# Two attention layers on one core: the second queries projected four slots earlier, the first queries stacked by GpSimd, projections by channel half, and another prologue

## The chip, the core and the metric

The kernel runs on one core of a Trainium2 chip. The metric is the device time of one execution in microseconds (us), the median of the runs. The engines are TensorE (PE in the profile, PEld for its weight loads), VectorE (DVE), ScalarE (ACT), GpSimd (POOL) and SyncE (SP, which here issues every DMA).

## The reference

An input x of 16 images, each 256 channels by 1024 positions, passes two attention layers, all in float32.

```
layer 0:  qkv = x^T Wp^T + bp, 4 heads of width 64
          a = softmax(q k^T / 8) v, for each head;  x1 = a Wo^T + bo + x
layer 1:  h = group_norm(x1), 8 groups;  q, k, v = qkv_w h, one head of width 256
          out = x1 + proj_w (v softmax(q^T k / 16)^T) + proj_b
```

## The kernel before

Every operand of a projection, a score or a value product is split into an upper part, rounded to the matmul's type (ScalarE writes it, line 747), and a lower part, what is left (VectorE writes it, lines 896 to 899, or GpSimd, line 1132). Three products then stand for one of full precision. For layer 0 a head has 64 channels, so the upper and the lower part of its queries lie under each other on 128 partitions of `q_st`, and those of its keys twice in `k_hh` and `k_ll`. A projection of queries or keys makes two heads at once, one on partitions 0 to 63, the other on 64 to 127. So halves have to be moved between partitions. The first queries (Q0, heads 0 and 1) are written by pieces of 64 partitions, straight to their place (lines 793 to 795 and 925 to 927). The second queries (Q1) have their lower part written to `x_stage` (line 930) and are moved by three DMAs (`stack_q`, line 411), the third after the first two have landed. Keys take four DMAs and, when these have landed, two more (`duplicate_k`, line 400).

A unit is a head and a half of the query positions (512), written H(head, half); layer 1 has two units an image. A unit has four tiles of 128 query positions. The program is a list of slots (`make_slots`, line 93), written out by hand; each engine walks the same list. In slot s TensorE does the value products of the tile of slot s - 2 (lines 712, 714), eight transposes of the probabilities of tile s (line 681), perhaps a filler, and the scores of tile s + 6 (line 513). ScalarE does two copies `pt_hi` of the transposes and an exponential (line 756), VectorE two `pt_lo` (line 896) and a maximum (line 1002). Fillers are projections: K0, Q0, Va, Vb, K1, Q1 for the next image, W0, W1 (output projection), g0, g1, va, vb (layer 1) for this one. Fillers and scores share a ring of two PSUM buffers: whoever takes a buffer waits until its last content has been read (`take_ring`, line 517).

An image has 40 slots, placed by the tables NEXT_FILL, THIS_FILL and THIS_DO, in which a number is the slot and a name the filler or task. The tasks are: x0, x1 and y0, y1 (the two channel halves of the first or the next image into upper and lower parts), VS (the values of the fourth head), O0, O1a, O1b (the attention output in `o_f` into parts), s0, s1 (squares for the group norm, ScalarE), m0, h0, m1, h1 (normalisation, GpSimd). Scores of H(0, first half) of the next image begin in slot 6, those of the second pair of heads in slot 22. When a unit's values are done (H(0, first half) in slot 17), ScalarE reads the lower half of its accumulator into `o_f` (`take_lower`, line 851), first thing in the slot, VectorE adds the other (line 989), and GpSimd multiplies by the reciprocals of the row sums (line 1144). These are sent by SyncE through DRAM to a row of SBUF (`spread_row`, line 427), where SyncE waits for the first transfer before it issues the second; VectorE's reciprocal of a unit waits until the row of the one before with the same half has come back (`sent_before`, line 1005). SyncE's queue is one fixed order (lines 447 to 507). The image after next is loaded by halves through `x_stage`, and ScalarE's y0 and y1 wait for it in their places.

The prologue has its own tables, PRO_FILL and PRO_DO: transposes and products of weights (w0 to w5), the first projections and the first 20 tiles; `lead_in` is the number of slots ahead of the first tile.

```
def rest_units(n):
    return [("H", 2, 1, n)] + heads(n, 3)
...
    for s in range(len(slots) - LEAD):
        slots[s].score = slots[s + LEAD].tile
```

Of the kernel before, what the change touches and what calls it, by code (L numbers as in the profile page):

```python
# [75 lines left out]
PRO_FILL = {0: "w0", 1: "w1", 2: "w2", 3: "K0", 4: "Q0", 5: "w3", 6: "w4", 7: "w5", 8: "Va", 9: "Vb", 14: "Q1", 16: "K1"}  # L76
PRO_DO = {0: ["x0", "x1"], 13: ["VS"], 20: ["y0"], 24: ["y1"], 33: ["O0"]}
NEXT_FILL = {0: "K0", 1: "Q0", 7: "Va", 9: "Vb", 11: "K1", 17: "Q1"}
# [14 lines left out]
def make_slots():  # L93
    lead_in = 9 + LEAD
# [18 lines left out]
    slots[10].stat = ("bo", 0)  # L113
    for s in (20, 24):
        slots[s].do = [(slots[s].do[0][0], 1)]
    for n, start in enumerate(starts):
        put(start, NEXT_FILL, {15: ["VS"]}, n + 1)
        put(start, THIS_FILL, THIS_DO, n)
        for s in EARLY:
            slots[start + s].early = True  # L120
        slots[start + 17].stat, slots[start + 18].stat = ("G1", n), ("G2", n)
        if n < END - 1:
            put(start, {}, {34: ["y0"], 37: ["y1"]}, n + 2)
            put(start, {}, {38: ["O0"]}, n + 1)
# [64 lines left out]
def some(x):  # L189
# [24 lines left out]
    "even_done": [f for f in fills_in_order() if f[0] == "Q0"],  # L214
# [3 lines left out]
    "split_lo": tasks("x0", "x1", "y0", "y1", "O0", "O1a", "O1b", "h0", "h1"),  # L218
# [20 lines left out]
def build_program(nc, x, Wp, bp, Wo, bo, norm_w, norm_b, qkv_w, proj_w, proj_b, out):  # L239
# [4 lines left out]
    with ctx:  # L244
# [77 lines left out]
        even_done = S["even_done"]  # L322
# [59 lines left out]

        def stat_wait(engine, name, n):
# [8 lines left out]
        def sp_program(sp):  # L392
# [18 lines left out]
            def stack_q(n):  # L411
# [3 lines left out]
                copy(q_st[high, 3, :].bitcast(F32), x_stage[high, :], q_moved)  # L415
                sp.wait_ge(q_moved, ((n + 1) * Q_COPIES - 1) * 16)
                copy(q_st[high, 2, :].bitcast(F32), x_stage[low, :], q_moved)
# [34 lines left out]
            for cc in range(CC):  # L452
                sp.dma_start((x_stage[:, :], o_f[:, 1, :])[cc], x_t[0, cc]).then_inc(x_loaded, 16)
            bp_v = bp.rearrange("(pr hh t d) -> hh d t pr", pr=2, hh=2, t=3)
# [7 lines left out]
            sp.dma_start(raw_wo, Wo.rearrange("(a p) c -> p a c", p=P)).then_inc(w_loaded, 16)  # L462
            sp.dma_start(raw_pj, proj_w.rearrange("(a p) c -> p a c", p=P)).then_inc(w_loaded, 16)
            sp.dma_start(raw_l1[:, 0:6, :], qkv_w.rearrange("(a p) c -> p a c", p=P)).then_inc(w_loaded, 16)
# [14 lines left out]
            for n in range(END):  # L479
# [29 lines left out]
        def pe_program(pe):  # L509
# [18 lines left out]
            def scores(tile):  # L528
# [3 lines left out]
                if layer == "H":  # L532
                    if c == 0 and it == 0 and h % 2 == 0:
# [3 lines left out]
                        if h == 0:  # L537
                            pe.wait_ge(lo_done, at("lo_done", ("Q0", n)))
# [35 lines left out]
            def filler(key):  # L574
# [31 lines left out]
                elif name[0] in "QK":  # L606
                    t, pair = "QK".index(name[0]), int(name[1])
                    if name == "K0":
                        if n == 0:
                            pe.wait_ge(lo_done, at("lo_done", ("w1", 0)))  # L610
                        x1 = ("x1" if n == 0 else "y1", n)
                        pe.wait_ge(split_hi, at("split_hi", x1))
                        pe.wait_ge(split_lo, at("split_lo", x1))
                    cols = slice(pair * P, (pair + 1) * P)
                    last = by_channel(dst, [wp_hi[:, cc, t, cols] for cc in range(CC)],
                                      [wp_lo[:, cc, t, cols] for cc in range(CC)], chan_hi, chan_lo)
# [3 lines left out]
                elif name[0] == "W":  # L620
                    pe.wait_ge(split_hi, at("split_hi", ("O0", n)))
# [11 lines left out]
                elif name[0] == "g":  # L633
                    pe.wait_ge(pool_hi, at("pool_hi", ("h1", n)))
                    pe.wait_ge(split_lo, at("split_lo", ("h1", n)))
                    cols = slice(int(name[1]) * P, (int(name[1]) + 1) * P)
                    last = by_channel(dst, [a_hi[:, cc, cols] for cc in range(CC)],
                                      [a_lo[:, cc, cols] for cc in range(CC)], *normed_of(n))
# [104 lines left out]
        def act_program(act):  # L743
# [15 lines left out]
            def fill_hi(key):  # L759
# [15 lines left out]
                elif name[0] in "QK":  # L775
# [8 lines left out]
                    if n:  # L784
# [6 lines left out]
                        else:  # L791
                            act.wait_ge(o_scaled, at("o_scaled", ("H", 2, 0, n - 1) if n > 1 else ("H", 1, 0, 0)))
                    if name == "Q0":
                        upper(q_st[low, 0, :], src[low, :], bias=bias0[low, 0, 0:1]).then_inc(even_done, 1)
                        last = upper(q_st[low, 1, :], src[high, :], bias=bias0[high, 0, 0:1])
                    else:
                        last = upper(dst[:, 2 * pair, :], src[:, :], bias=bias0[:, t, pair:pair + 1])
                elif name[0] == "V":
# [8 lines left out]
                    if name == "Va":  # L807

                        act.wait_ge(split_lo, at("split_lo", ("y1" if n else "x1", n)))
# [383 lines left out]
```

## Time and profile before

| what | value |
|---|---|
| runs: median (lowest to highest of 3) | 2810.55 us (2809.1 to 2813.2) |
| profiled execution: its time, its span | 2809.99 us, 2808.3 us |
| TensorE busy, share of the span | 2714.8 us, 97% |
| VectorE / ScalarE / GpSimd busy | 1966.8 / 1792.4 / 751.8 us |
| mean granted clock of TensorE | 0.995 |

The span is the time between the first and the last instruction of one profiled execution. Busy time is the time in which an engine has an instruction running; as matmuls are pipelined, a busy TensorE can still be slower than it could be. The clock is the share of TensorE's full 2.4 GHz that was granted.

### The profile page before, as it was taken

To read this page: it belongs to the slowest core of one execution; us is meant where nothing else is said; L and a number is where in the kernel's file an instruction comes from. 1 tells how busy PE (TensorE), PEld (TensorE's weight loads), DVE (VectorE), ACT (ScalarE), POOL (GpSimd) and SP (SyncE) were. 2 spreads that over 40 slices of the span, in tenths; PEclk is the share of its full clock that TensorE was granted. 3 is DMA by queue.
4 is the path that set the end of the run, shared out by engine and by line. 5 is a ranking of instruction groups with operands and counts; after the bars stand their busy time and mean duration, and the time that the engine had idled before them with its cause. 6 is when DMAs were issued, how large, how long until landed. Compare 5 with 4: busy or idle time off the path is not lost.

```text
span 2808.3 us, 40723 instructions
## 1 busy us (share of the span) xinstructions
PE 2714.8 (97%) x15476; PEld 2265.0 (81%) x15476; DVE 1966.8 (70%) x2729; ACT 1792.4 (64%) x3099; POOL 751.8 (27%) x537
## 2 busy tenths in 40 slices
PE   6799999999999999999999999999999999999999
PEld 5588888788888888888888887888888888888877
DVE  3677776867768677676776767677686776767854
ACT  4676665756657576675666757666575765757743
POOL 0114223141322313223132231412323132231242
PEclk9899999999999999999999999999999999999999
DMA  3231221302222031220312203122120221303100
GB/s 77 49 68 27 66 50 35 72 16 65 51 48 59 26 69 35 53 62 20 76 27 65 52 25 78 18 67 51 46 59 22 63 47 47 67 20 76 22 27 23
DMA packets 121843, 135.04 MB, mean 48 GB/s; under 512 B 79664, under 2 KB 81712, under 8 KB 121648
## 3 DMA queue, kind: packets, MB, share of 16 engines
q1 hardware_dynamic: 121648, 132.44, 21.6%
q8 instruction: 123, 2.02, 0.4%
q14 instruction: 72, 0.59, 0.2%
HBM read 52.44 MB, written 17.04 MB: 25 GB/s over the span
## 4 chain that ended last, share of the span: by engine, by line
PE 81%; DVE 10%; ACT 3%; POOL 2%; DMA 2%; issue 1%; SPq 1%; POOLq 0%; DVEq 0%; ACTq 0%
PE ring L513 45%; PE acc L513 13%; PE tbank L681 12%; PE acc L712 6%; PE acc L714 6%; DVE pt_lo L896 4%; DVE negmax L1002 2%; DVE q_st L899 1%; ACT q_st L747 1%; ACT pt_hi L747 1%; DVE o_f L989 1%; DVE k_ll L899 1%; POOL o_f L1144 1%; DVE x_stage L899 1%; POOL og_lo L1132 1%
## 5 line engine op out<-in xcount | busy, mean ns | idle before, releaser
L747 ACT ACTIVATE pt_hi<-tbank 128x512 fp32r<-128x512 f32 x1280 | 702.6, 596 | 580.3 <-PE tbank L681 570.4
L896 DVE TENSOR_TENSOR pt_lo<-tbank,pt_hi 128x512 fp32r<-128x512 f32 x1280 | 820.8, 682 | 283.2 <-ACT pt_hi L747 282.3
L1002 DVE TENSOR_REDUCE negmax<-ring 128x1 f32<-128x1024 f32 x640 | 775.9, 1212 | 106.9 <-PE ring L513 105.6
L756 ACT ACTIVATE probs<-ring,negmax 128x1024 f32<-128x1024 f32 x640 | 716.2, 1119 | 104.5 <-DVE negmax L1002 101.4
L681 PEld LDWEIGHTS tbank<-ident_word,probs_word 128*128 128x128 f32 x5120 | 507.9, 140 | 143.0 <-DVE pt_lo L896 61.6
L681 PE MATMUL tbank<-ident_word,probs_word 128*128 128x128 f32 x5120 | 537.7, 245 | 29.1 <-DVE pt_lo L896 24.0
L513 PE MATMUL ring<-k_hh,q_st 128*128 128x512 f32 x1024 | 432.0, 422 | 26.9 <-DVE q_st L899 20.7
L513 PE MATMUL ring<-k_ll,q_st 128*128 128x512 f32 x1024 | 403.4, 394 | 0.0
L712 PE MATMUL acc<-pt_hi,v_st 128*128 128x512 f32 x1024 | 402.1, 393 | 0.0
L714 PE MATMUL acc<-pt_lo,v_st 128*128 128x512 f32 x1024 | 402.1, 393 | 0.0
L1083 POOL TENSOR_TENSOR probs<-probs,rden 128x1024 f32<-128x1024 f32 x128 | 242.4, 1894 | 445.0 <-DVE rden L1016 444.9
L1144 POOL TENSOR_TENSOR o_f<-o_f,rden_row 64x512 f32<-64x512 f32 x64 | 82.4, 1287 | 647.3 <-DVE o_f L989 646.1
L513 PEld LDWEIGHTS ring<-k_hh,q_st 128*128 128x128 f32 x1024 | 192.5, 188 | 64.6 <-DVE q_st L899 22.8
L712 PEld LDWEIGHTS acc<-pt_hi,v_st 128*128 128x128 f32 x1024 | 192.9, 188 | 41.9
L714 PEld LDWEIGHTS acc<-pt_lo,v_st 128*128 128x128 f32 x1024 | 193.0, 188 | 41.3
L513 PEld LDWEIGHTS ring<-k_ll,q_st 128*128 128x128 f32 x1024 | 193.9, 189 | 27.2
L513 PE MATMUL ring<-chan_hi,og_hi 128*128 128x512 f32 x480 | 194.7, 406 | 0.4
L513 PE MATMUL acc<-pt_hi,v_hi 128*128 128x512 f32 x480 | 189.3, 394 | 0.7 <-DVE resid L995 0.7
L513 PE MATMUL ring<-chan_lo,og_hi 128*128 128x512 f32 x480 | 188.0, 392 | 0.0
L513 PE MATMUL ring<-chan_hi,og_lo 128*128 128x512 f32 x480 | 187.7, 391 | 0.0
L513 PE MATMUL acc<-pt_hi,v_lo 128*128 128x512 f32 x480 | 187.5, 391 | 0.0
L1132 POOL TENSOR_TENSOR chan_lo<-x_stage,chan_hi 128x1024 fp32r<-128x1024 f32 x46 | 110.3, 2398 | 233.9 <-ACT chan_hi L747 232.6
(166 smaller groups left out, 3755.3 us busy)
## 6 DMA issues: line engine op xcount, KB each, us to landing
k_hh<-k_hh SPq DMA_DIRECT2D x96, 256.0 KB, 3.6
k_ll<-k_ll SPq DMA_DIRECT2D x96, 256.0 KB, 4.6
x_stage<-in_x_dram SPq DMA_DIRECT2D x31, 512.0 KB, 4.2
resid<-in_x_dram SPq DMA_DIRECT2D x30, 512.0 KB, 6.1
out_dram<-resid SPq DMA_DIRECT2D x60, 256.0 KB, 4.0
q_st<-x_stage SPq DMA_DIRECT2D x32, 256.0 KB, 3.6
rden_row<-rden_rows SPq DMA_DIRECT2D x64, 128.0 KB, 3.8
rden_rows<-rden SPq DMA_DIRECT2D x256, 1.0 KB
```

Of the source, the lines that this page charges most:

```text
L513: last = nc.tensor.matmul(dst, lhs, rhs, start=start and i == 0, stop=stop and i == len(terms) - 1)
L681: last = nc.tensor.transpose(tbank[jt % 2][:, q * P:(q + 1) * P].bitcast(F32R), probs_word[:, buf(u, q), jt * P:(jt + 1) * P], ident_word[ ...
L712: nc.tensor.matmul(acc[c][:, :], v, hi, start=first, stop=False)
L714: last = nc.tensor.matmul(acc[c][:, :], v, lo, start=False, stop=final)
L747: return nc.scalar.activation(dst, src, ACT.Identity, **kw)
L756: nc.scalar.activation(probs[:, b, :], ring[ring_buffer(tile)][:, :], ACT.Exp, bias=negmax[:, b:b + 1], accum_out=den[:, b:b + 1]).then_in ...
L896: return nc.vector.tensor_tensor(dst, src, hi.bitcast(F32), ALU.subtract)
L899: return nc.vector.scalar_tensor_tensor(dst, src, bias, hi.bitcast(F32), ALU.add, ALU.subtract)
L1002: nc.vector.tensor_reduce(negmax[:, b:b + 1], ring[ring_buffer(tile)][:, :], axis=AX.X, op=ALU.max, negate=True).then_inc(max_done, 1)
L1083: pool.tensor_tensor(probs[:, b, :], probs[:, b, :], rden[:, b:b + 1].to_broadcast([P, HW]), ALU.mult).then_inc(norm_done, 1)
L1132: pool.tensor_tensor(lo[:, cc, cols], src, hi[:, cc, cols].bitcast(F32), ALU.subtract).then_inc(split_lo, 1)
L1144: pool.tensor_tensor(o, o, row_of(u)[part, :], ALU.mult).then_inc(o_scaled, 1)
```

## The change

Q1 moves from slot 17 to slot 13 (in the prologue from 14 to 13). Its lower part goes to `o_f[:, 0, :]`, the attention buffer, except for the first image; `stack_q` reads it from there, SyncE issues it ahead of the row transfer of H(0, second half), and `take_lower` of H(0, first half) waits for its three DMAs. Q0 is written like Q1, one piece of 128 partitions on ScalarE and one on VectorE; its lower part goes to `o_f[:, 0, :]` as well, and GpSimd moves three pieces of 64 partitions (task q0). `by_channel` runs over channel halves outside and column halves inside, and waits for each part where it is first read. In the prologue the lead-in is a slot shorter, the weights are loaded before the biases, x0's lower part is written by VectorE, K0 and Q0 stand ahead of w2 to w5, the values behind the first score tile, y0 and y1 are placed in slots 21 and 27, and the second half of the next image is loaded one row transfer sooner. The diff, cut to its core; g0 and g1 wait for h0 and h1 in the way that the output projection does for its parts.

```diff
-PRO_FILL = {0: "w0", 1: "w1", 2: "w2", 3: "K0", 4: "Q0", 5: "w3", 6: "w4", 7: "w5", 8: "Va", 9: "Vb", 14: "Q1", 16: "K1"}
-PRO_DO = {0: ["x0", "x1"], 13: ["VS"], 20: ["y0"], 24: ["y1"], 33: ["O0"]}
-NEXT_FILL = {0: "K0", 1: "Q0", 7: "Va", 9: "Vb", 11: "K1", 17: "Q1"}
+PRO_FILL = {0: "w0", 1: "w1", 2: "K0", 3: "Q0", 4: "w2", 5: "w3", 6: "w4", 7: "w5", 9: "Va", 10: "Vb", 13: "Q1", 15: "K1"}
+PRO_DO = {1: ["x0", "x1"], 3: ["q0"], 12: ["VS"], 21: ["y0"], 27: ["y1"], 32: ["O0"]}
+NEXT_FILL = {0: "K0", 1: "Q0", 7: "Va", 9: "Vb", 11: "K1", 13: "Q1"}
...
-    lead_in = 9 + LEAD
+    lead_in = 8 + LEAD
     starts, order = [], [None] * lead_in + tiles_of(first_units(0))
...
-    slots[10].stat = ("bo", 0)
-    for s in (20, 24):
+    slots[11].stat = ("bo", 0)
+    for s in (21, 27):
...
-        put(start, NEXT_FILL, {15: ["VS"]}, n + 1)
+        put(start, NEXT_FILL, {1: ["q0"], 15: ["VS"]}, n + 1)
...
-    "even_done": [f for f in fills_in_order() if f[0] == "Q0"],
+    "q0_moved": [(*key, i) for key in tasks("q0") for i in range(3)],
+    "x0_lo": tasks("x0"),
...
+        def lower_q1(n):
+            return o_f[:, 0, :] if n else x_stage[:, :]
...
                 copy(q_st[low, 3, :].bitcast(F32), q_st[high, 2, :].bitcast(F32), q_moved)
-                copy(q_st[high, 3, :].bitcast(F32), x_stage[high, :], q_moved)
+                copy(q_st[high, 3, :].bitcast(F32), lower_q1(n)[high, :], q_moved)
                 sp.wait_ge(q_moved, ((n + 1) * Q_COPIES - 1) * 16)
-                copy(q_st[high, 2, :].bitcast(F32), x_stage[low, :], q_moved)
+                copy(q_st[high, 2, :].bitcast(F32), lower_q1(n)[low, :], q_moved)
...
             for cc in range(CC):
...
+            sp.dma_start(raw_wo, Wo.rearrange("(a p) c -> p a c", p=P)).then_inc(w_loaded, 16)
+            sp.dma_start(raw_pj, proj_w.rearrange("(a p) c -> p a c", p=P)).then_inc(w_loaded, 16)
+            sp.dma_start(raw_l1[:, 0:6, :], qkv_w.rearrange("(a p) c -> p a c", p=P)).then_inc(w_loaded, 16)
...
-            sp.dma_start(raw_wo, Wo.rearrange("(a p) c -> p a c", p=P)).then_inc(w_loaded, 16)
-            sp.dma_start(raw_pj, proj_w.rearrange("(a p) c -> p a c", p=P)).then_inc(w_loaded, 16)
-            sp.dma_start(raw_l1[:, 0:6, :], qkv_w.rearrange("(a p) c -> p a c", p=P)).then_inc(w_loaded, 16)
...
-            spread_row(("H", 1, 0, 0), reuse=("ring_full", (("H", 1, 1, 0), IT - 1)))
...
             load_x(1, 1)
+            spread_row(("H", 1, 0, 0), reuse=("ring_full", (("H", 1, 1, 0), IT - 1)))
...
                 duplicate_k(1, n + 1)
+                stack_q(n + 1)
...
-                stack_q(n + 1)
                 spread_row(("H", 1, 0, n + 1))
...
                         if h == 0:
-                            pe.wait_ge(lo_done, at("lo_done", ("Q0", n)))
+                            pe.wait_ge(q0_moved, at("q0_moved", ("q0", n, 2)))
...
-            def by_channel(dst, w_hi, w_lo, a_h, a_l):
-                for j in range(2):
-                    cols = slice(j * HALF, (j + 1) * HALF)
-                    last = products(dst[:, cols], [
-                        (l[cc], r[:, cc, cols]) for cc in range(CC)
-                        for l, r in ((w_hi, a_h), (w_hi, a_l), (w_lo, a_h))])
+            def by_channel(dst, w_hi, w_lo, a_h, a_l, ready=None):
+                for cc in range(CC):
+                    for j in range(2):
+                        cols = slice(j * HALF, (j + 1) * HALF)
+                        if ready:
+                            ready(cc, j)
+                        last = products(dst[:, cols], [
+                            (l[cc], r[:, cc, cols]) for l, r in ((w_hi, a_h), (w_hi, a_l), (w_lo, a_h))],
+                            start=cc == 0, stop=cc == CC - 1)
...
-                    if name == "K0":
-                        if n == 0:
-                            pe.wait_ge(lo_done, at("lo_done", ("w1", 0)))
-                        x1 = ("x1" if n == 0 else "y1", n)
-                        pe.wait_ge(split_hi, at("split_hi", x1))
-                        pe.wait_ge(split_lo, at("split_lo", x1))
+                    if name == "K0" and n == 0:
+                        pe.wait_ge(lo_done, at("lo_done", ("w1", 0)))
+                    def channels(cc, j):
+                        if name == "K0" and j == 0:
+                            x = (f"{'y' if n else 'x'}{cc}", n)
+                            pe.wait_ge(split_hi, at("split_hi", x))
+                            if x == ("x0", 0):
+                                pe.wait_ge(x0_lo, 1)
+                            else:
+                                pe.wait_ge(split_lo, at("split_lo", x))
...
-                                      [wp_lo[:, cc, t, cols] for cc in range(CC)], chan_hi, chan_lo)
+                                      [wp_lo[:, cc, t, cols] for cc in range(CC)], chan_hi, chan_lo, channels)
...
-                    pe.wait_ge(pool_hi, at("pool_hi", ("O1b", n)))
-                    pe.wait_ge(split_lo, at("split_lo", ("O1b", n)))
+                    def attention(cc, j):
+                        if (cc, j) == (0, 0):
+                            pe.wait_ge(split_hi, at("split_hi", ("O0", n)))
+                            pe.wait_ge(split_lo, at("split_lo", ("O0", n)))
+                        elif cc == 1:
+                            part = ("O1" + "ab"[j], n)
+                            pe.wait_ge(pool_hi, at("pool_hi", part))
+                            pe.wait_ge(split_lo, at("split_lo", part))
...
-                                      [wo_lo[:, cc, cols] for cc in range(CC)], *og_of(n))
+                                      [wo_lo[:, cc, cols] for cc in range(CC)], *og_of(n), attention)
...
-                        else:
-                            act.wait_ge(o_scaled, at("o_scaled", ("H", 2, 0, n - 1) if n > 1 else ("H", 1, 0, 0)))
-                    if name == "Q0":
-                        upper(q_st[low, 0, :], src[low, :], bias=bias0[low, 0, 0:1]).then_inc(even_done, 1)
-                        last = upper(q_st[low, 1, :], src[high, :], bias=bias0[high, 0, 0:1])
-                    else:
-                        last = upper(dst[:, 2 * pair, :], src[:, :], bias=bias0[:, t, pair:pair + 1])
+                    last = upper(dst[:, 2 * pair, :], src[:, :], bias=bias0[:, t, pair:pair + 1])
...
                 act.wait_ge(pv_done, at("pv_done", (u, JT - 1)))
-                if (h, c) == (0, 0) and n:
-                    act.wait_ge(split_lo, at("split_lo", ("O0", n - 1)))
+                if (h, c) == (0, 0):
+                    if n:
+                        act.wait_ge(q_moved, (n + 1) * Q_COPIES * 16)
+                    else:
+                        act.wait_ge(q0_moved, at("q0_moved", ("q0", n, 2)))
...
-                elif name == "Q0":
-                    dve.wait_ge(even_done, at("even_done", key))
...
-                    lower(q_st[high, 0, :], src[low, :], q_st[low, 0, :], bias=bias0[low, 0, 0:1])
-                    dve.wait_ge(hi_done, at("hi_done", key))
-                    last = lower(q_st[high, 1, :], src[high, :], q_st[low, 1, :], bias=bias0[high, 0, 0:1])
+                    if n:
+                        dve.wait_ge(split_lo, at("split_lo", ("O0", n - 1)))
+                    last = lower(o_f[:, 0, :], src[:, :], q_st[:, 0, :], bias=bias0[:, 0, 0:1])
...
-                    dve.wait_ge(v3_lo, at("v3_lo", ("VS", n)))
-                    last = lower(x_stage[:, :], src[:, :], q_st[:, 2, :], bias=bias0[:, 0, 1:2])
+                    if n:
+                        dve.wait_ge(q0_moved, at("q0_moved", ("q0", n, 2)))
+                    else:
+                        dve.wait_ge(v3_lo, at("v3_lo", ("VS", n)))
+                    last = lower(lower_q1(n), src[:, :], q_st[:, 2, :], bias=bias0[:, 0, 1:2])
...
-                if name == "VS":
+                if name == "x0":
+                    dve.wait_ge(split_hi, at("split_hi", key))
+                    lower(chan_lo[:, 0, :], stage_of(name), chan_hi[:, 0, :]).then_inc(x0_lo, 1)
+                elif name == "VS":
...
-                    if name in ("m0", "m1"):
+                    if name == "q0":
+                        moves = [(q_st[low, 1, :], q_st[high, 0, :].bitcast(F32), hi_done),
+                                 (q_st[high, 1, :], o_f[high, 0, :], lo_done), (q_st[high, 0, :], o_f[low, 0, :], lo_done)]
+                        for i, (dst, moved, made) in enumerate(moves):
+                            if behind:
+                                pool.wait_ge(*behind)
+                            pool.wait_ge(made, at("hi_done" if i == 0 else "lo_done", ("Q0", n)))
+                            pool.tensor_copy(dst, moved).then_inc(q0_moved, 1)
+                            behind, halves = (q0_moved, at("q0_moved", ("q0", n, i))), True
+                    elif name in ("m0", "m1"):
...
-                            pool.wait_ge(q_moved, min(n + 2, B) * Q_COPIES * 16)
+                            pool.wait_ge(v3_lo, at("v3_lo", ("VS", min(n + 1, END))))
...
-                    elif name[0] in "xyOh":
+                    elif name[0] in "xyOh" and name != "x0":
...
```

## Rows read from the trace of the kernel before

**Rows 1.** TensorE's windows of one image (us, busy us and matmuls, granted clock, DMA share, GB/s).
```profile
1003.46:1174.59 171.13, 168.48 (x965) 1.00 0.24 49
```

**Rows 2.** TensorE's waits, whole span (waiting line <- released by: us in total, times, longest).
```profile
PE ring L513 <- DVE q_st L899: 24.1, 16, 3.4
...
PE ring L513 <- POOL og_lo L1132: 8.0, 15, 0.5
...
PE ring L513 <- POOL k_ll L1132: 1.5, 1, 1.5
```

**Rows 3.** Timeline, slots 1 and 2 of an image, and GpSimd's nearest rows.
```profile
986.56 2.40 POOL L1132 TENSOR_TENSOR og_lo<-o_f,og_hi 128x1024 fp32r<-128x1024 f32 x1 [2.11 <-ACT og_hi L747]
...
1002.31 2.25 ACT L747 ACTIVATE q_st<-ring,bias 64x1024 fp32r<-64x1024 f32 x2 [0.97 <-PE ring L513]
...
1003.46 2.58 DVE L899 SCALAR_TENSOR_TENSOR q_st<-ring,bias,q_st 64x1024 fp32r<-64x1024 f32 x2 [1.99 <-ACT q_st L747]
...
1006.10 0.50 PE L513 MATMUL ring<-k_hh,q_st 128*128 128x512 f32 x1 [1.38 <-DVE q_st L899]
...
1073.05 1.04 POOL L1128 CAST chan_hi<-o_f 128x1024 fp32r<-128x1024 f32 x1
```

**Rows 4.** Timeline, slots 17 and 18 of the same image.
```profile
1060.83 0.59 ACT L862 ACTIVATE o_f<-acc 64x512 f32<-64x512 f32 x1 [2.80 <-PE acc L714]
...
1061.47 0.48 PE L513 MATMUL ring<-chan_hi,wp_hi 128*128 128x512 f32 x1
...
1064.51 1.12 ACT L747 ACTIVATE q_st<-ring,bias 128x1024 fp32r<-128x1024 f32 x1 [0.89 <-PE ring L513]
...
1065.66 1.28 DVE L899 SCALAR_TENSOR_TENSOR x_stage<-ring,bias,q_st 128x1024 f32<-128x1024 f32 x1 [1.71 <-ACT q_st L747]
...
1068.00 1.06 ACT L747 ACTIVATE pt_hi<-tbank 128x512 fp32r<-128x512 f32 x2
```

**Rows 5.** Timeline of SyncE's queue; last, the landing of the copy issued at 1071.1.
```profile
484.37 1.12 SPq L398 DMA_DIRECT2D k_hh<-k_hh  x2
...
491.20 0.46 SPq L398 DMA_DIRECT2D k_hh<-k_hh  x1
...
1045.04 1.24 SPq L398 DMA_DIRECT2D k_hh<-k_hh  x2
...
1054.15 0.46 SPq L398 DMA_DIRECT2D k_hh<-k_hh  x1
...
1066.97 0.47 SPq L398 DMA_DIRECT2D q_st<-q_st  x1
1067.48 4.10 SPq L398 DMA_DIRECT2D q_st<-x_stage  x2
...
DMA to landing us min/median/max: 3.1/3.1/3.1
```

**Rows 6.** Timeline of the start; last, one stretch of TensorE's windows.
```profile
11.04 1.06 ACT L747 ACTIVATE chan_hi<-x_stage 128x1024 fp32r<-128x1024 f32 x1 [1.83 <-DMA o_f<-in_x_dram]
...
18.98 0.72 PE L593 MATMUL ring<-ident_word,probs_word 128*128 128x128 f32 x4 [9.93 <-DMA probs<-in_L_conv_qkv_w_dram]
...
27.38 1.17 SPq L398 DMA_DIRECT2D k_hh<-k_hh  x2
...
52.40 0.49 PE L513 MATMUL ring<-chan_hi,wp_hi 128*128 128x512 f32 x1 [0.21 <-ACT probs L756]
...
76.32 0.79 PE L681 MATMUL tbank<-ident_word,probs_word 128*128 128x128 f32 x8
...
108.06 1.06 ACT L747 ACTIVATE chan_hi<-x_stage 128x1024 fp32r<-128x1024 f32 x1 [12.84 <-DMA x_stage<-in_x_dram]
...
110.38 1.35 PE L681 MATMUL tbank<-ident_word,probs_word 128*128 128x128 f32 x8 [12.90 <-DVE pt_lo L896]
...
118.22 0.80 PE L681 MATMUL tbank<-ident_word,probs_word 128*128 128x128 f32 x8
...
110.40:116.00 5.60, 5.60 (x24) 0.50 0.05 0
```

More of the change, by code:

```diff
@@ L217 @@
     "pool_hi": tasks("O1a", "O1b", "h0", "h1"),
-    "split_lo": tasks("x0", "x1", "y0", "y1", "O0", "O1a", "O1b", "h0", "h1"),
+    "split_lo": tasks("x1", "y0", "y1", "O0", "O1a", "O1b", "h0", "h1"),
     "v3_lo": tasks("VS"),
@@ L321, in build_program @@
         row_back, row_sent = (S["row_back0"], S["row_back1"]), sem("row_sent")
-        even_done = S["even_done"]
+        q0_moved, x0_lo = S["q0_moved"], S["x0_lo"]
         hi_done, lo_done, acc_lower, acc_done = S["hi_done"], S["lo_done"], S["acc_lower"], S["acc_done"]
@@ L620, in filler @@
                 elif name[0] == "W":
-                    pe.wait_ge(split_hi, at("split_hi", ("O0", n)))
-                    pe.wait_ge(pool_hi, at("pool_hi", ("O1b", n)))
-                    pe.wait_ge(split_lo, at("split_lo", ("O1b", n)))
+                    def attention(cc, j):
[6 more added lines that the diff above has]
+                            pe.wait_ge(split_lo, at("split_lo", part))
                     cols = slice(int(name[1]) * P, (int(name[1]) + 1) * P)
                     last = by_channel(dst, [wo_hi[:, cc, cols] for cc in range(CC)],
-                                      [wo_lo[:, cc, cols] for cc in range(CC)], *og_of(n))
+                                      [wo_lo[:, cc, cols] for cc in range(CC)], *og_of(n), attention)
                 elif name == "G1":
@@ L633, in filler, with normed @@
                 elif name[0] == "g":
-                    pe.wait_ge(pool_hi, at("pool_hi", ("h1", n)))
-                    pe.wait_ge(split_lo, at("split_lo", ("h1", n)))
+                    def normed(cc, j):
+                        if j == 0:
+                            pe.wait_ge(pool_hi, at("pool_hi", (f"h{cc}", n)))
+                            pe.wait_ge(split_lo, at("split_lo", (f"h{cc}", n)))
                     cols = slice(int(name[1]) * P, (int(name[1]) + 1) * P)
                     last = by_channel(dst, [a_hi[:, cc, cols] for cc in range(CC)],
-                                      [a_lo[:, cc, cols] for cc in range(CC)], *normed_of(n))
+                                      [a_lo[:, cc, cols] for cc in range(CC)], *normed_of(n), normed)
                 else:
@@ L807, in fill_hi @@
                     if name == "Va":
-                        act.wait_ge(split_lo, at("split_lo", ("y1" if n else "x1", n)))
+                        if n:
+                            act.wait_ge(split_lo, at("split_lo", ("y1", n)))
+                        else:
+                            act.wait_ge(x0_lo, 1)
                     last = nc.scalar.activation(stage[:, jt, :], view[:, :, HEADS - 1, :], ACT.Identity)
@@ L924, in fill_lo @@
                 elif name == "Q0":
-                    lower(q_st[high, 0, :], src[low, :], q_st[low, 0, :], bias=bias0[low, 0, 0:1])
-                    dve.wait_ge(hi_done, at("hi_done", key))
-                    last = lower(q_st[high, 1, :], src[high, :], q_st[low, 1, :], bias=bias0[high, 0, 0:1])
+                    if n:
+                        dve.wait_ge(split_lo, at("split_lo", ("O0", n - 1)))
+                    last = lower(o_f[:, 0, :], src[:, :], q_st[:, 0, :], bias=bias0[:, 0, 0:1])
                 elif name == "Q1":
-                    dve.wait_ge(v3_lo, at("v3_lo", ("VS", n)))
-                    last = lower(x_stage[:, :], src[:, :], q_st[:, 2, :], bias=bias0[:, 0, 1:2])
+                    if n:
+                        dve.wait_ge(q0_moved, at("q0_moved", ("q0", n, 2)))
+                    else:
+                        dve.wait_ge(v3_lo, at("v3_lo", ("VS", n)))
+                    last = lower(lower_q1(n), src[:, :], q_st[:, 2, :], bias=bias0[:, 0, 1:2])
                 elif name[0] == "K":
```

## The prediction

> **What bounds the kernel now.** I read the windows of one image first [rows 1]: an image takes 171.13 us and TensorE is busy in 168.48 of them. The change removes no matmul, so it can only gain where TensorE waits, and it loses wherever it adds a wait. The profiled execution took 2809.99 us (span 2808.3, so 1.7 around it), 0.6 under the median of 2810.55; sums are made against 2810.0.
>
> The list of TensorE's waits comes next [rows 2]: 1.5 us an image for the lower part of the first queries, 0.5 for the lower part of the attention, and 1.5 once near the end. Then the timeline of slots 1 and 2 [rows 3], of slot 17 [rows 4] and of the SyncE queue [rows 5], because the change adds a wait of ScalarE for a DMA. Last the start of the kernel [rows 6], where TensorE stands still for 9.93 and 12.90 us.
>
> **Slots 1 and 2: the first queries.** Now ScalarE writes two half-height pieces in 2.25 us and VectorE two more in 2.58, one after the other, and the next score waits: it starts at 1006.10 [rows 3]. Afterwards each does one full-height piece, 1.12 and 1.28 us as the second queries show [rows 4]. VectorE then ends at 1003.46 + 1.28 = 1004.74 in place of 1006.04, and as it works without a gap through the next slots, the whole 1.3 us stay: **-1.28 us an image**. The three GpSimd copies have no row; the nearest is the 128x1024 conversion, 1.04 us, as the time of an operation goes by columns [rows 3]. Three in series and a VectorE step between give q_st whole at about 1007. The scores that read it are five slots (13 us) on, so even three times that price costs nothing, and GpSimd has nothing else there. VectorE's new wait for the lower half of the previous attention costs nothing either: GpSimd ended it at 986.56 + 2.40 = 988.96, 14 us ahead. ScalarE's old wait for o_scaled goes and was never last.
>
> **Slot 13 in place of 17.** Moved with it: one projection (1061.47 to 64.31, 2.84 us of TensorE), one ScalarE piece (1.12), one VectorE piece (1.28) and three DMAs [rows 4]. At slots 13 to 15 the projection covers what TensorE waits for before W0, the 0.53 for og_lo (8.0 over 15) [rows 2] and some 0.6 of small waits for VectorE; a wait of 0.2 to 0.3 behind the projection itself moves along. So TensorE reaches the end of head (0, first half) at slot 17 later by 2.84 - 1.1 = 1.7 us: ScalarE, which read it at 1060.83 [rows 4], is ready at 1062.55. From there ScalarE is the path: 0.6 for that read, 1.1 for two pt_hi, 1.2 for the exponential, 2.4 for the two squares, together 5.3, to the pt_hi of slot 18, which was at 1068.00. The projection that used to hide the squares is gone. Without any other wait the pt_hi would come at 1067.85, **-0.15**.
>
> But that read of ScalarE writes o_f, where the lower part of the second queries now lies until its last DMA has landed. If that is at T, the slot shifts by **T - 62.7** us (T counted from 1000), and everything behind it in ScalarE's queue, pt_hi first, waits with it; TensorE has one slot of work in hand, then it waits too. T comes from the SyncE queue [rows 5]. The change puts the three copies right behind the six of K1. K1's last pair is issued at 1054.15, because its first four came out of the queue at 1045.04 only. The first two query copies follow at 55.3, the third when all have landed. Bounds for four copies in flight: a pair alone took 4.1 (1066.97 to 71.1), so if the K pair does not disturb at all the four take 1.15 + 4.1 = 5.2; four of K took 6.83 (484.37 to 491.20) with a quiet queue and 9.11 (1045.04 to 54.15) behind a row broadcast. The third copy landed 3.1 after its issue. I take 6.8, as no broadcast runs at 1054: T = 54.15 + 6.8 + 3.1 = 64.05. Ends: 62.5 (no wait) and 66.35. The shift is 64.05 - 62.7 = +1.35, between -0.15 and +3.65.
>
> An image thus changes by 1.35 - 1.28 = +0.07, between -1.43 and +2.37; fifteen images: **+1**, between -21.5 and +35.5. The row of head (0, second half) is sent some 8 us later than now and has four slots of room; m1's wait for the copies becomes one for VS, earlier than it.
>
> The order by channel half costs nothing (same matmuls, same weight loads). In an image its one use, W0's first half before O1b, is already covered by the moved projection; near the end it hides the 1.46 us wait behind nine matmuls (2.0 us): **-1.5**.
>
> **The start.** The y0 and y1 conversions stand in ScalarE's queue ahead of pt_hi and wait for the DMA of the next image: at 108.06 ScalarE had stood 12.84 us [rows 6]. From the transposes at 76.32 to those at 118.22 seven slots take 41.9 us. A slot in this phase takes 2.56, so 24.0 are lost, the half clock after the stops with them. Afterwards y0 comes one slot further into the scores and two slots later counted in tiles (the lead-in is a slot shorter), y1 four tiles later, and its load is issued before the second row transfer. By the same queue the data of y0 are there within 1 us of need and those of y1 some 6 us ahead. What remains: about 0.8 for y0 and 1.0 for y1 in ScalarE's queue, and, since SyncE's chain does not get faster, waits of VectorE's reciprocals for a returned row, 0.9 and 1.5; the rest is small. So 24.0 - 4.6 = **-19.4** (between -12 and -23).
>
> Ahead of that, K0 no longer waits for the weights that TensorE waited for until 18.98 [rows 6]. It needs the converted x, which starts at 11.04 today; with the weights' DMAs right behind it I let it land at 12.5 (11 to 14). Then K0 starts at 15.0, its lower half ends at 22.7 instead of 27.4, and the K copies land 6.8 + 4.1 = 10.9 later, at 33.6. Here the new order loses: the value projections now stand behind the first score tile, which needs those copies, and the second half of them waits for the eviction of the first. Following the ring tile by tile, Q1 starts at 49.6 instead of 52.40. TensorE stands some 4 us before the first score. The clock was granted at half in 110.4 to 116.0, right behind the stop of 12.90 us. I take 2.5 gained: **-2.5** (0 to -5). The Trainium skill, "TensorE: Matmul & The Clock Gate", "HAM oscillation", has stops between bursts of matmuls bring the half clock back each time; by that rule the stop of 4 us would cost 2 more and the start would give 0.9. The rows agree for 12.90 us; for 4 us I leave it inside the range.
>
> **Sum:** 2810.0 + 1 - 1.5 - 19.4 - 2.5 = **2788 us**. A measurement of this kernel can tell 0.2% (5.6 us) from no change.
>
> **Rivals.**
> (A) The forecast, 2788, its own range 2775 to 2803. Chance 0.50.
> (B) The query copies land before ScalarE needs o_f (T below 62.7). For it: a pair alone takes 4.1. Against: the four of K never took under 6.8. Price: 15 x -1.43 = -21.5 in place of +1: 2765. Chance 0.17. By the Trainium skill, "DMA: Bandwidth & Descriptors", "Anatomy of one DMA", a transfer costs a fixed 2.0 us plus its bytes at 436 GB/s, an estimate of 4.4 us for the four and 2.6 for the last: that would be this case; the rows, 6.8 to 9.1, speak against it.
> (C) Slower: ScalarE's read at slot 17 waits in full. The four copies take 9.1 as K1's did, T = 66.35, +2.37 an image, +35.5: 2810.0 + 35.5 - 23.4 = 2822. It decides from 15 (x - 1.28) = 23.4, x = 2.84, T = 65.5. For it: that very four in this very stretch took 9.1. Against: a broadcast ran beside it, which comes later now. TensorE would then stand 3.4 us in each image, and a half clock could add to it. Chance 0.18.
> (D) The start does not give its gain: SyncE's serial row transfers become its bound and the reciprocals wait some 3 us each at three units, or the next image is late again; the start gives 10 in place of 22: 2800. Chance 0.10.
> The rest, 0.05, is something that I don't see. That the change does not do what it says is no rival of weight: each of its steps is a plain move in program order.
>
> **Numbers.** Faster: nearly all of A, all of B and two thirds of D, 0.74; within 0.2% 0.08; slower 0.18, which is C. The range reaches from 2763, under B, to 2815, which leaves out most of C.
>
> **What would show it.** In the profile after: VectorE's first-query piece once an image at 1.28; the next score without its 1.38 us wait; W0 without a wait for og_lo; ScalarE's read of the accumulator at line 862 waiting for a q_st DMA, about 1.5 us an image (A), none (B) or 3.8 (C); no stop of 12.90 us and none of 6 in the first 120 us; the period of an image at 171.2 (A), 169.7 (B) or 173.5 (C). Wrong would be: a new wait of VectorE at the reciprocals in every image, or first scores that wait for the GpSimd copies.

## The result and the profile after

The changed kernel takes 2797.62 us (median of 5 runs, 2794.5 to 2797.9) against 2810.55: a ratio of 0.9950, interval 0.9935 to 0.9964. It is faster by 0.5%, some 13 us. The forecast was 2788, the range 2763 to 2815. The profiled execution took 2794.52 us, its span is 2792.8; it was the fastest of the five, 3.1 under the median.

I cut that span at VectorE's first-query piece of each image from the second on, fifteen cuts. To the first of them 131.22 us pass (before 147.98), from there to the last, fourteen periods, 2395.05 (before 2395.34), and then 266.53 to the end (before 264.98). So in this execution the start gave 16.8, the images 0.3, and the end took 1.5 back, 15.5 in all.

The windows after, of one image that is typical and of one that is not (us, busy us of PE, PEld, DVE, ACT and POOL, granted clock, DMA share, GB/s), beside [rows 1]:

```profile
1157.11:1327.55 170.44, 168.25 (x965) 140.71 (x964) 121.20 (x170) 110.22 (x192) 50.12 (x36) 1.00 0.21 49
1668.21:1843.97 175.76, 169.34 (x965) 141.48 (x964) 121.19 (x169) 110.43 (x192) 50.10 (x36) 0.98 0.22 47
```

The waits of TensorE after, beside [rows 2]:

```profile
PE tbank L704 <- DVE pt_lo L919: 27.8, 19, 6.3
PE acc L518 <- ACT o_f L868: 17.2, 15, 1.3
PE ring L518 <- DMA k_ll<-k_ll: 2.4, 1, 2.4
```

and those of ScalarE:

```profile
ACT o_f L885 <- DMA q_st<-o_f: 70.9, 15, 9.3
```

The 24.1 us for q_st, the 8.0 for og_lo and the 1.5 for k_ll of [rows 2] are gone. In their place ScalarE's read of the accumulator (line 862 before, 885 now) waits in every image for a query copy, and TensorE waits 1.15 us an image for ScalarE's squares, because the projection that hid them has moved to slot 13.

The timeline after, one image, with the rows that answer to [rows 3] (first queries), [rows 4] (slots 13 and 17) and [rows 5] (SyncE):

```profile
1157.11 1.28 DVE L922 SCALAR_TENSOR_TENSOR o_f<-ring,bias,q_st 128x1024 f32<-128x1024 f32 x1 [1.99 <-ACT q_st L770]
...
1157.21 1.04 POOL L1134 CAST q_st<-q_st 64x1024 fp32r<-64x1024 f32 x1 [14.60 <-ACT q_st L770]
1158.53 2.14 POOL L1134 CAST q_st<-o_f 64x1024 fp32r<-64x1024 f32 x2 [0.28 <-DVE o_f L922]
...
1197.03 1.24 SPq L403 DMA_DIRECT2D k_hh<-k_hh  x2
...
1200.53 1.28 DVE L922 SCALAR_TENSOR_TENSOR o_f<-ring,bias,q_st 128x1024 f32<-128x1024 f32 x1 [1.27 <-ACT q_st L770]
...
1205.52 0.46 SPq L403 DMA_DIRECT2D k_hh<-k_hh  x1
...
1206.66 0.60 SPq L403 DMA_DIRECT2D q_st<-q_st  x1
1207.31 5.94 SPq L403 DMA_DIRECT2D q_st<-o_f  x2
...
1215.83 0.60 ACT L885 ACTIVATE o_f<-acc 64x512 f32<-64x512 f32 x1 [3.96 <-DMA q_st<-o_f]
```

VectorE writes the first queries in one piece of 1.28 us, and q_st is whole at 1160.7. The second queries are ready at 1201.8, but their copies stand behind K1's six: K1's first four are issued from 1197.03, the last pair at 1205.52, the query copies at 1206.66, and the third of them is out of the queue at 1213.25. ScalarE reads 2.58 later, when it has landed. Its landing, counted from its issue:

```profile
DMA to landing us min/median/max: 3.0/3.0/3.0
```

The start after, beside [rows 6]:

```profile
80.95 1.15 PE L704 MATMUL tbank<-ident_word,probs_word 128*128 128x128 f32 x8 [1.57 <-DVE pt_lo L919]
...
105.85 0.45 SPq L442 DMA_DIRECT2D rden_row<-rden_rows  x1
...
115.56 1.26 POOL L1181 TENSOR_TENSOR o_f<-o_f,rden_row 64x512 f32<-64x512 f32 x1 [14.69 <-DMA rden_row<-rden_rows]
...
116.86 1.06 ACT L770 ACTIVATE og_hi<-o_f 128x1024 fp32r<-128x1024 f32 x1 [6.53 <-POOL o_f L1181]
...
119.27 1.00 PE L704 MATMUL tbank<-ident_word,probs_word 128*128 128x128 f32 x6 [6.35 <-DVE pt_lo L919]
```

The stops of 6.29 and 12.90 us for the next image's data are gone: 1.57 is left of them. But a new one of 6.35 stands at O0, ahead of which ScalarE waits for GpSimd, and GpSimd for the reciprocals' row of head (1, second half): issued at 105.85, there at 115.5. A reciprocal of VectorE waits 5.12 us for that row too:

```profile
115.53 0.18 DVE L1081 RECIPROCAL rden<-den 128x4 f32<-128x4 f32 x1 [5.12 <-DMA rden_row<-rden_rows]
```

### The profile page after: what moved, and what is told of

The parts are those of the page before. It is cut to its first block, busy times and chain, and to the rows that moved or that the text cites. A ratio compares the mean times of both kernels' runs of the same rounds, so it can differ in the third digit from the quotient of the medians.

```text
span 2792.8 us, 40884 instructions
## 1 busy us (share of the span) xinstructions
PE 2714.1 (97%) x15476; PEld 2265.3 (81%) x15476; DVE 1944.6 (70%) x2714; ACT 1773.9 (64%) x3083; POOL 800.7 (29%) x584
## 4 chain that ended last, share of the span: by engine, by line
PE 69%; DMA 15%; DVE 7%; ACT 4%; SPq 3%; issue 2%; POOL 0%; ACTq 0%; DVEq 0%; POOLq 0%
PE ring L518 36%; PE acc L518 13%; PE tbank L704 10%; DMA rden_rows<-rden 6%; PE acc L735 5%; PE acc L737 5%; DMA q_st<-o_f 5%; DMA k_ll<-k_ll 4%; DVE pt_lo L919 3%; SPq L403 2%; DVE negmax L1029 1%; ACT pt_hi L770 1%; ACT probs L779 1%; ACT o_f L868 1%; DVE o_f L922 1%
## 5 line engine op out<-in xcount | busy, mean ns | idle before, releaser
L1181 POOL TENSOR_TENSOR o_f<-o_f,v_lo 64x512 f32<-64x512 f32 x32 | 41.1, 1285 | 491.6 <-DVE o_f L1016 491.5
```

The costliest lines, as they stand in the source:

```text
L1181: pool.tensor_tensor(o, o, row_of(u)[part, :], ALU.mult).then_inc(o_scaled, 1)
```

## The experiments

Twelve runs on three chips, four on each: e1, e2, e3 and e6 on the first, e4, e7, e8 and e10 on the second, e11 to e14 on the third. The kernel before measured 2810.4, 2809.2 and 2810.2 us on them. The changed kernel itself was run again on the third alone (e11); elsewhere a distance to it is one to the 2797.62 above. Every number of a period or a read below is from the profile: the read is ScalarE's at slot 17, counted from VectorE's first-query piece of its image.

**e1: the query copies ahead of K1's last pair.**

```diff
-                duplicate_k(1, n + 1)
-                stack_q(n + 1)
+                k_and_q(n + 1)   # K1's first four, two of Q1, the third of Q1, K1's last pair
```

> The changed kernel, but SyncE issues the query copies between the first four copies of K1 and its last pair, so they go out about 5 us sooner. Theory (A): what takes the 1.28 us of every image back is ScalarE's read at slot 17, which waits for the last query copy. With the copies ready before it the read waits for TensorE alone, and an image falls by about 1.35 us: 15 x 1.35 = 20, so about 2777 us, period 169.7. Rival (R): the wait at slot 17 runs beside another limit (the four slots without a projection behind it, in which TensorE and ScalarE have no slack), and VectorE's 1.28 us were never on the path: then the ScalarE wait goes and the time stays, 2795 to 2800, period 171.1.

Measured 2765.61 us (ratio 0.984, 0.9827 to 0.9854), 32 us under the changed kernel. One image of it, first its windows, then its timeline:

```profile
1148.31:1317.57 169.26, 167.78 (x965) 140.69 (x964) 121.19 (x170) 110.28 (x192) 50.14 (x36) 1.00 0.23 49
```

```profile
1193.04 0.46 SPq L403 DMA_DIRECT2D q_st<-q_st  x1
1193.54 6.26 SPq L403 DMA_DIRECT2D q_st<-o_f  x2
1199.85 0.60 SPq L403 DMA_DIRECT2D k_hh<-k_hh  x1
...
1205.86 0.59 ACT L899 ACTIVATE o_f<-acc 64x512 f32<-64x512 f32 x1 [2.79 <-PE acc L751]
```

The copies are out 5 us sooner in the image, the read waits for TensorE alone, at 57.51 to 57.59 us in every image, and all periods lie between 169.21 and 169.37. Theory A holds, but it gained half as much again as it said (32 for 20). The reads of the changed kernel show why, with one image in a row (all from its trace):

```
image at   read    period   169.3 + (read - 57.55)
 301.71    58.61   170.33   170.36
 812.87    60.13   171.84   171.88
1668.21    64.05   175.76   175.80
2015.21    58.08   169.85   169.83
 984.71    59.36   172.40   171.11
```

A us that the last copy is late makes the image a us longer. The median read is 58.79, but two of the fifteen come at 64.05 and 62.73, so the mean is 59.50: 1.95 late, 29 us in fifteen images. The image at 984.71 is 1.3 above the law. In it the clock fell to half for a while, 66.6 us behind its first-query piece. The same goes for the changed kernel on the third chip (e11): five of its fourteen periods lie 1.0 to 1.3 above the law, 5.2 us together, and these five hold such a stretch, 64 to 66 us behind the piece; the law holds within 0.1 in the other nine. (In the images with the latest read, 1668.21 here and its like in e11, the half clock begins within the stop and they keep to the law.) So late reads have a second price in the clock, which this one profile hardly shows. In the image of e11 at 1329.89, columns as above:

```profile
1394.00:1397.20 3.20, 3.20 (x14) 2.67 (x14) 2.77 (x6) 2.36 (x6) 1.31 (x5) 0.50 0.15 33
```

**e6 and e14: the second queries back in slot 17** (two chips).

```diff
-NEXT_FILL = {0: "K0", 1: "Q0", 7: "Va", 9: "Vb", 11: "K1", 13: "Q1"}
+NEXT_FILL = {0: "K0", 1: "Q0", 7: "Va", 9: "Vb", 11: "K1", 17: "Q1"}
-            return o_f[:, 0, :] if n else x_stage[:, :]
+            return x_stage[:, :]
```

> The changed kernel with the second queries projected in slot 17 again, their lower part in x_stage and the copies behind the row broadcast. What is left of the change is the first queries by GpSimd, the order by channel half and the new start. Theory (A): no wait of ScalarE for a copy, 1.28 us less an image than before, so about 2797.6 - 20 = 2777. Rival (R), the first queries give nothing an image: 2795 to 2800.

> The changed kernel with the second queries back in slot 17, beside the changed kernel. Theory (A): 2760 to 2763 as on the other chip, since nothing in it waits for a copy; its distance to the changed kernel is 15 times (mean of the read's lateness over 57.56 us, plus 0.3). Rival (R): it moves with the chip as the changed kernel does.

Measured 2761.81 us (0.9826, 0.9813 to 0.9840) and, on the third chip, 2759.58 (0.9817, 0.9804 to 0.9831), there 41 us under the changed kernel beside it. Its period is 168.99 on one and 168.98 on the other. So the move to slot 13 costs 0.30 an image even with early copies (e1) and about 2.1 as it stands. By its own formula, 15 x (1.7 + 0.3), e14 was to be 30 under; 41 is more. Of the rest 4.4 are the start, at 130.4 in place of 134.8, and 5.2 the half clock in five images of e11.

**e2: the first queries alone, on the kernel before.**

```diff
-PRO_DO = {0: ["x0", "x1"], 13: ["VS"], ...
+PRO_DO = {0: ["x0", "x1"], 4: ["q0"], 13: ["VS"], ...
-                        upper(q_st[low, 0, :], src[low, :], bias=bias0[low, 0, 0:1]).then_inc(even_done, 1)
...
+                    last = lower(o_f[:, 0, :], src[:, :], q_st[:, 0, :], bias=bias0[:, 0, 0:1])
```

> The kernel before with the first queries stacked by GpSimd and nothing else of the change. Theory (A): VectorE's 1.28 us of every image stay on the path: 16 x 1.28 = 20.5, so 2790 us, and the score after them loses its 1.38 us wait. Rival (R): VectorE catches up in a later gap, 2808 to 2811.

Measured 2786.15 us (0.9912, 0.9897 to 0.9927): 24.2 less where 20.5 were expected. The period goes from 171.09 to 169.70, 1.39 for VectorE's 1.28; the start gives 1.9 and the end 1.4.

**e10: the order by channel half taken out, second queries in slot 17.**

```diff
-                for cc in range(CC):
-                    for j in range(2):
-                        ...
+                for j in range(2):
+                    last = products(dst[:, cols], [(l[cc], r[:, cc, cols]) for cc in range(CC) for l, r in ...])
```

> The kernel with the second queries back in slot 17, and the four projections in the old order: all waits ahead, one half of the columns after the other. Theory (A): with nothing moved into slots 13 to 15, TensorE's wait for the lower part of the attention (0.53 an image before) and what rides on it come back: the period goes from 169.0 to 169.7, 10 us in all, and 1.5 at the end: about 2773 us. Rival (R): the order by channel half is worth nothing an image, and the 0.7 come from the start's later phase: 2762 to 2764.

Measured 2774.4 us (0.9872, 0.9856 to 0.9889), 12.6 above e6, the period 169.73 for 168.99. At the end TensorE's wait of 1.46 us for k_ll is back, and the end takes 263.6 us for e6's 261.0. The row that comes back is TensorE's wait for the attention's lower part:

```profile
PE ring L518 <- POOL og_lo L1164: 8.4, 15, 0.8
```

**e4 and e12: the same order taken out of the changed kernel** (two chips).

> The changed kernel with the four projections in the old order. Theory (A): in an image the second queries' projection in slot 13 and ScalarE's wait at slot 17 cover what the order by channel half saves, so only the end loses 1.5: 2797 to 2801 us, period as in the changed kernel. Rival (R): the order saves 0.7 an image here too: about 2808 us.

> The changed kernel with the four projections in the old order, again, beside the changed kernel. Theory (A): 0 to 4 us above the changed kernel on this chip. Rival (R): 12 us below it.

**e7 and e13: each GpSimd copy done twice** (two chips).

```diff
-                        for i, (dst, moved, made) in enumerate(moves):
+                        for i in range(6):
+                            dst, moved, made = moves[i // 2]
```

> The changed kernel with each of GpSimd's three copies of the first queries done twice. Theory (A): they have 13 us for what takes 6 and GpSimd has nothing else there, and VectorE beside it is not slowed: no change, 2795 to 2800 us. Rival (R): the scores of head 1 wait for the copies, or VectorE's pieces beside them get longer than 1.28 us: 5 us more in an image would be 2870, and 0.3 a tile 2802.

> The changed kernel with each GpSimd copy done twice, again, beside the changed kernel. Theory (A): within 4 us of the changed kernel on this chip. Rival (R): 18 us below it.

On the second chip they measured 2785.4 (0.9918, 0.9904 to 0.9933) and 2779.46 us (0.9902, 0.9885 to 0.9918), both below the changed kernel's 2797.62, which neither theory had. That extra work saves 18 us was hard to believe, so I suspected the chip and ran the changed kernel beside both:

**e11: the changed kernel itself, on the third chip.**

> The changed kernel itself, on the chip of the next three. Theory (A): the time of the changed kernel hangs on when the query copies land, and those landings differ by some tenths of a us from chip to chip; so it measures here what its two variants measured on the last chip, and all three stand together, at 2780 to 2788 us. Rival (R): the landings are the same, the change stays at 2797, and the old order of the projections and the double copies each make the kernel faster by 12 to 18 us.

It took 2800.49 us (0.9959, 0.9945 to 0.9972), e12 2803.68 (0.9974, 0.9963 to 0.9984) and e13 2799.64 (0.9956, 0.9944 to 0.9969). Beside each other the old order costs 3.2, within intervals that overlap, and the double copies nothing. My expectation that all three would stand at 2780 to 2788 was wrong, since the third chip has the landings of the first; what it shows is the same thing from the other side. On the second chip the median read of e7 is 57.79 and its mean period 170.18; on the third, the same kernel (e13) has 58.82 and 171.40. It is not the landing alone: SyncE issues K1's first four 39.6 us behind the piece in e7 and 40.3 in e13, so the whole queue runs some 0.7 sooner there. And of the 17 us between their images, later reads are 11 and the half clock, in six images of e13 and in one of e7, the rest. The kernel before, e6 and e14, in which nothing on the path waits for a copy, differ by no more than 2.3 us between chips.

**e3: the changed kernel with the start of before.**

```diff
-PRO_FILL = {0: "w0", 1: "w1", 2: "K0", 3: "Q0", 4: "w2", ... 13: "Q1", 15: "K1"}
+PRO_FILL = {0: "w0", 1: "w1", 2: "w2", 3: "K0", 4: "Q0", ... 14: "Q1", 16: "K1"}
-            sp.wait_ge(split_lo, at("split_lo", ("y0", 1)))
-            load_x(1, 1)
             spread_row(("H", 1, 0, 0), reuse=...)
+            sp.wait_ge(split_lo, at("split_lo", ("y0", 1)))
+            load_x(1, 1)
```

> The changed kernel with the start of before: its order of fills and tasks, weight loads behind the vectors, the load of the next image's second half behind the row. Theory (A): the start is worth all that the change brought, 16.8 us in the trace: 2814 us, the stop of some 13 us behind the y conversions is back, and an image keeps its 171.1. Rival (R): the later part of the change gives some of it, 2800 to 2808.

Measured 2812.7 us (1.0008, 0.9999 to 1.0017): 15 above the changed kernel, no better than before. Its mean period is 171.29, beside e1's 169.29 on the same chip. In its trace TensorE's stop behind the y conversion is back:

```profile
108.75 1.35 PE L704 MATMUL tbank<-ident_word,probs_word 128*128 128x128 f32 x8 [12.64 <-DVE pt_lo L919]
```

So the new start was all of the gain, and the rest of the change, Q1's move with it, summed to about nothing. The first queries of the second image are at 145.06 here, so of the 16.8 us ahead of them 13.8 belong to the new start and 2.9 to the rest.

**e8: rows of the start sent sooner, second queries in slot 17.**

```diff
             stack_q(0)
+            send_row(("H", 0, 1, 0))
             duplicate_k(1, 0)
             load_x(1, 0)
-            spread_row(("H", 0, 1, 0))
+            return_row(("H", 0, 1, 0))
+            send_row(("H", 1, 0, 0))
             sp.wait_ge(split_lo, at("split_lo", ("y0", 1)))
             load_x(1, 1)
-            spread_row(("H", 1, 0, 0), reuse=...)
+            return_row(("H", 1, 0, 0), reuse=...)
```

> The kernel with the second queries back in slot 17, and in the start the row of head (0, second half) sent ahead of K1's copies and that of head (1, first half) ahead of the load of the next image's second half, with the wait for the scores moved behind both sends. Theory (A): in the start TensorE stops 2.1 us at 90.5 and 4.4 us at 116 because SyncE's chain of rows, 10 us each, brings them late; sent some 8 us sooner, both stops and the half clock after them go: about 8 us less than with the second queries back alone, 2754 us, the first image's first queries at 125 in place of 132.9. Rival (R): the rows do not land sooner, or K1's copies come too late for head 2, and the stop comes back under another name: 2758 to 2766.

Measured 2755.05 us (0.9807, 0.9792 to 0.9821), the fastest of all: 1.9% under the kernel before, 4.5 and 6.8 us under the two runs of e14 and e6. The timeline around O0's place and the one stop that is left:

```profile
85.57 1.35 PE L723 MATMUL tbank<-ident_word,probs_word 128*128 128x128 f32 x8 [3.55 <-DVE pt_lo L935]
103.60 1.12 PE L723 MATMUL tbank<-ident_word,probs_word 128*128 128x128 f32 x8 [0.23 <-DVE pt_lo L935]
114.52 1.14 PE L723 MATMUL tbank<-ident_word,probs_word 128*128 128x128 f32 x8 [0.23 <-DVE pt_lo L935]
```

```profile
83.25 1.06 ACT L789 ACTIVATE chan_hi<-x_stage 128x1024 fp32r<-128x1024 f32 x1 [3.67 <-DMA x_stage<-in_x_dram]
```

The stop at O0 (4.4 us in e6) is gone, which shows that the chain of rows made it; the y0 load, now behind the row's send, comes later, and its stop grew to 3.55. The first queries of the second image are at 127.9, for 132.9 in e6 and 130.4 in e14, not at 125.

## Why the prediction was right, and where a step was not

**Slots 1 and 2: right.** -1.28 an image was forecast, -1.39 measured (e2). Doubling the GpSimd copies cost nothing (e13 beside e11), as argued.

**Slot 13: right mechanism, one term of it mis-sized.** In this frame the working had the read at 57.8 without and 59.3 with the wait (62.55 and 64.05 less the 3.46 to the first-query piece of [rows 3] and less 1.28). Measured: 57.55 without (e1), 58.79 as the median with it. The pieces of T, as medians of fifteen images, were 8.5 us from K1's first four to its pair (row used: 9.11), 7.1 from the pair to the third query copy (6.8 taken; 6.5 to 7.9), and 3.0 for that one to land (3.1 taken). What the one number could not hold is the spread: one read in each profile with this wait comes 5 to 8 us late. With the mean, the wait is 1.95 and not 1.5. As the no-wait period is 169.29 and not 169.70, the two misses cancel, and 171.2 was forecast where 171.08 was measured. Rival B's case is e1's: a period of 169.29 for its 169.7, its price right in kind (-21.5 in place of +1 was forecast, 32 less measured). On the second chip the changed kernel's two variants come 12 and 18 of these 32 us towards it, and in five of the fifteen images of e7 the read waits for TensorE and no copy.

**The channel halves: right as far as it went.** That the order brings nothing within an image holds in the changed kernel: without it (e12 beside e11) the wait for og_lo does not come back, and the 3.2 us lie within intervals that overlap. The 1.5 us at the end came, as the wait of 1.46 is gone, but were covered: in the last image the read came at 62.73, 5.2 late, and the end is 1.55 longer. With the second queries left in slot 17 the order is worth 0.74 an image and 2.5 at the end (e10, e6): the moved projection had only hidden what the order removes.

**The start: the step that failed.** Its second term was too small: the second queries' projection starts at 47.25 for 52.40, 5.15 sooner where 2.5 were taken, as TensorE waited 2.44 us for K before the first score, not 4. (By the rule of its aside on a stop of 4 us, 2 more, this term would have left 0.5 and not 0.9; the stop was 2.44 us and the clock behind it full.) Its first term, -19.4 from there on, measured -11.6. The step that failed is "waits of VectorE's reciprocals for a returned row, 0.9 and 1.5; the rest is small": the second such wait took 5.12 us, and O0 waits for the same row, that of head (1, second half), through GpSimd, so that TensorE stood 6.35 us, with the clock at half for 3.6 us behind it. I had charged the y data and the reciprocals against SyncE's chain, but not GpSimd's multiply that O0 needs. The sign "none of 6 in the first 120 us" failed with it. Rival D named this bound; it came at 16.8 in place of its 10 or my 21.9. Even these 16.8 hold 2.9 of other parts (e3), and in e11, the same kernel, the start gave 13.2, with 8.0 us of stop at O0.

**The sum.** 2788 against 2797.6: in the profiled execution, 2794.5, 5 us more than forecast are the start and 3 the end, and the images took 1 less; the other 3 are its distance to the median. The slower four of the five runs had a granted clock of 0.991 to 0.994 for its 0.995, which fits the half clock of e11, but only the profiled execution shows where it fell. That the total came inside the range is in part luck: a start 5 us short and late reads that took back the end met images in which two misses cancel. None of the rivals is what happened. C's 2.37 an image was not reached, though its law (a us of T, a us an image) is the one that the runs confirm.

## What to carry to other kernels

A buffer that is borrowed for staging turns its last copy's landing into a deadline of the owner. Count the deadline against everything that the queue issues ahead of it, and forecast with the spread of the landing, not its median: on the path a late one counts in full. And a gain that several parts of a change claim should be looked for with one part undone: here three parts were worth 24 (e2), 13 (e10) and 15 us (e3), and the fourth took 36 of them (e6). Each was taken from or added to another kernel, so they need not add up to the 13 measured.

## What the runs showed of the hardware

**Landings differ by chip.** The same kernel took 2779.5 and 2799.6 us on two chips (e7, e13), where the kernel before moved by 1 us. So a kernel that waits for a copy on its path took another time on another chip. Each chip was used at one time only, so these runs cannot tell a chip from its hour.

**One late copy, always in the same image.** In the changed kernel ScalarE reads 7.3 us after the third query copy of the image at 1668.21 has left the queue (2.5 in most); in e3, e4, e7 and e11 the read is late by 5 to 8 us in that image again, the tenth of the fifteen, and by 1.4 to 4 in the last. Why stays open.

**The clock.** Windows of the changed kernel, columns as above: behind the wait before the first score, behind the first stop, behind the one at O0, and in the image at 984.71.

```profile
31.40:36.00 4.60, 4.54 (x31) 4.30 (x32) 1.23 (x1) 1.67 (x4) 0.00 (x0) 1.00 0.01 4
82.40:85.20 2.80, 2.80 (x8) 2.15 (x7) 2.40 (x5) 2.18 (x4) 0.00 (x0) 0.50 0.00 0
119.80:122.70 2.90, 2.90 (x12) 2.42 (x12) 2.25 (x3) 2.41 (x6) 0.63 (x1) 0.50 0.12 13
1052.00:1056.00 4.00, 4.00 (x18) 3.23 (x18) 3.05 (x4) 2.25 (x5) 3.44 (x7) 0.66 0.16 33
```

The half clock (1.2 GHz) came 1 us behind the end of the stop of 1.57 us, within the stop of 6.35 (at 116.0, 3.1 us after it began), and in the image at 984.71 behind two stops of 1.05 and 1.29, beside the 1.3 us by which that image breaks the law above. Behind the wait of 2.44 us before the first score the clock stood at full. The Trainium skill, "TensorE: Matmul & The Clock Gate", "HAM oscillation", has stops between bursts bring the half clock back each time, in a kernel that waits 3 to 5 us for each tile; here stops, most of them shorter, did so in three of these four places.

**The copies.** The third query copy, alone in its queue, lands 3.0 us after its issue, and from K1's pair to it, with four copies in flight, 7.1 us pass (median). By the Trainium skill, "DMA: Bandwidth & Descriptors", "Anatomy of one DMA", which fits a fixed 2.0 us plus the bytes at 436 GB/s to transfers that GpSimd issues, an estimate for these, which SyncE issues, is 2.6 and 4.4. Both rows are above it. Rival B, whose case it would have been, had the copies land ahead of the read: that came about in no image of the changed kernel on the third chip or in the first profile, and in five of fifteen in e7 on the second.
